# A GRU with a projection on one core: the start-up's biases, first gate sums and program position rearranged

## The edit

The biases are loaded as 128 rows of 12 values, one row a partition, behind `h0` instead of ahead of it. One VectorE transpose of 32 by 32 blocks, from an input that repeats each value 32 times, spreads them, and a copy puts them in order. ScalarE copies bias sums of r, z and n into the PSUM banks of steps 0 and 1; the input products of r and z of these two steps are accumulated there directly (`direct_product`), and only the n part goes through `take_inputs`. The first group of x comes in two halves, the weights `w_hz` in two halves on two queues, and `w_out` no longer waits for the first half of `w_ih`. `addr_align` puts the first instruction of TensorE's part at slot 4 of a block of 256 instruction slots.

```diff
+FETCH, FIRST_SLOT = 256, 4
+WARM = 2
...
-            load_x(0, 0)
+            load_first_x(0, s_x[0])
             sp.dma_start(wi[:, 0].rearrange("p j n -> p (j n)"), w_ih[:, 0, :]).then_inc(s_wi[0], 16)
             sp.dma_start(wh[:, 0].rearrange("p j n -> p (j n)"), w_hh[:, 0, :]).then_inc(s_wh[0], 16)
-
-            sp.wait_ge(s_wi[0], 16)
+            sp.dma_start(wh_z[:, 0].rearrange("p j n -> p (j n)"), w_hz[:, 0, :]).then_inc(s_wz[0], 16)
+            load_first_x(1, s_xb)
             sp.dma_start(wt[:, :, :], w_out).then_inc(s_wo, 16)
...
-            act.dma_start(bias_row[:, :], gate_biases.rearrange("j a n -> a (j n)")).then_inc(s_bias, 16)
             act.dma_start(h_init[:, :], h0).then_inc(s_h0, 16)
+            act.dma_start(bias_cols[:, :], gate_biases.rearrange("j a (p k) -> (j a p) k", p=B)).then_inc(s_bias, 16)
...
-            act.wait_ge(s_flags, 6)
-            act.wait_ge(s_inputs, 1)
-            seed(0)
+            act.wait_ge(s_flags, 2 * GATES)
+            act.wait_ge(s_gbias, 2)
+            for i in range(2):
+                act.activation(ps_sums[i], gate_bias[:, 1:, :], ACT.Copy).then_inc(s_seed, 1)
...
+            def direct_product(t, parts):
+                for c in parts:
+                    if t == 0:
+                        pe.wait_ge(s_wi[c], 16)
+                    x = x_in[:, t, c, :]
+                    tiles(ps_r[t], x, wi[:, c], BW, 2 * BW)
+                    tiles(ps_z[t], x, wi[:, c], 2 * BW, 3 * BW)
+                    done = tiles(input_bank(t)[:, 0:BW], x, wi[:, c], 0, BW, start=c == 0, stop=c == 1, seeded=False)
+                    if c == HALVES - 1:
+                        done.then_inc(s_gi, 1)
...
-            spread_biases()
+            pe.addr_align(FETCH, offset=FIRST_SLOT, max_nops=0)
...
             for _ in range(WARM):
                 keep_warm()
-            input_product(0, 0, 0)
-
-            pe.wait_ge(s_spread, 1)
-            set_flags(ps_gates[BIAS_BANK[0]][:, BIAS_BANK[1], :])
-            input_product(1, 1, 0)
+            pe.wait_ge(s_x[0], 16)
+            pe.wait_ge(s_seed, 1)
+
+            direct_product(0, (0,))
+            pe.wait_ge(s_seed, 2)
+            direct_product(1, (0,))
+            direct_product(0, (1,))
+            direct_product(1, (1,))
...
+            dve.wait_ge(s_bias, 16)
+            dve.transpose(bias_turned[:, :, :].rearrange("p k e -> p (k e)"),
+                          bias_cols[:, :].unsqueeze(2).to_broadcast([P, BIASES // B, B])).then_inc(s_biasp, 1)
             dve.wait_ge(s_biasp, 1)
-            dve.tensor_copy(biases[:, :, :, :].rearrange("p i g e -> p (i g e)"), ps_biases).then_inc(s_spread, 1)
+            dve.tensor_copy(biases[:, :, :, :].rearrange("p i g e -> p (i g e)").rearrange("p (e k) -> p e k", e=B),
+                            bias_turned[:, :, :].rearrange("p k e -> p e k")).then_inc(s_biasp, 1)
```

More of the change, by code:

```diff
@@ L52 @@
 BIASES = 2 * GATES * BW
-WARM = 1
-BIAS_BANK = 1, 1
+DIRECT = 2
+FETCH, FIRST_SLOT = 256, 4
+WARM = 2
 def gru_projection_kernel(nc, xT, x_rows, h0, w_ih, w_hh, w_hz, gate_biases, w_out, b_out, y_rows):
@@ L91, in gru_projection_kernel @@
         hT = sb("hT", [P, HALVES, RING, B])
-        bias_row = ctx.enter_context(nc.sbuf_tensor("bias_row", [1, BLOCKS * BIASES], F32))
+        bias_cols = sb("bias_cols", [P, BIASES // B])
+        bias_turned = sb("bias_turned", [P, BIASES // B, B])
         biases = sb("biases", [P, 2, GATES, BW])
-        gate_bias = sb("gate_bias", [P, GATES, BW])
+        gate_bias = sb("gate_bias", [P, GATES + 1, BW])
         inputs = sb("inputs", [P, 2, GATES + 1, BW, 2])
@@ L113, in gru_projection_kernel @@
         ps_r, ps_z, ps_n = ([g[:, k, :] for g in ps_sums] for k in range(GATES))
-        ps_biases = ps_all[BIAS_BANK[0]][:, BIAS_BANK[1], 2 * BW:]
         ps_in = pb("ps_in")[:, 0:GATES * BW]
@@ L122, in gru_projection_kernel @@
         s_wh = [sem(f"s_wh{c}") for c in range(HALVES)]
-        s_wz = sem("s_wz")
+        s_wz = [sem(f"s_wz{c}") for c in range(HALVES)]
         s_wo = sem("s_wo")
@@ L127, in gru_projection_kernel @@
         s_biasp = sem("s_biasp")
-        s_spread = sem("s_spread")
         s_obias = sem("s_obias")
@@ L136, in gru_projection_kernel @@
         s_gbias = sem("s_gbias")
+        s_xb = sem("s_xb")
         s_gi = sem("s_gi")
@@ L182, in store, with load_first_x @@
                 sp.dma_start(y_rows[bass.ds(g * P, P), :], y[:, slot, :]).then_inc(s_stored, 16)
-            load_x(0, 0)
+            def load_first_x(part, signal):
+                steps = slice(part * GROUP // 2, (part + 1) * GROUP // 2)
+                sp.dma_start(x_in[:, steps, :, :].rearrange("p t c b -> p (t c b)"),
+                             xT[:, part * GROUP // 2 * BW:(part + 1) * GROUP // 2 * BW]).then_inc(signal, 16)
+            load_first_x(0, s_x[0])
             sp.dma_start(wi[:, 0].rearrange("p j n -> p (j n)"), w_ih[:, 0, :]).then_inc(s_wi[0], 16)
             sp.dma_start(wh[:, 0].rearrange("p j n -> p (j n)"), w_hh[:, 0, :]).then_inc(s_wh[0], 16)
-            sp.wait_ge(s_wi[0], 16)
+            sp.dma_start(wh_z[:, 0].rearrange("p j n -> p (j n)"), w_hz[:, 0, :]).then_inc(s_wz[0], 16)
+            load_first_x(1, s_xb)
             sp.dma_start(wt[:, :, :], w_out).then_inc(s_wo, 16)
@@ L223, in _ @@
         def _(act):
-            act.dma_start(bias_row[:, :], gate_biases.rearrange("j a n -> a (j n)")).then_inc(s_bias, 16)
             act.dma_start(h_init[:, :], h0).then_inc(s_h0, 16)
+            act.dma_start(bias_cols[:, :], gate_biases.rearrange("j a (p k) -> (j a p) k", p=B)).then_inc(s_bias, 16)
             act.dma_start(wi[:, 1].rearrange("p j n -> p (j n)"), w_ih[:, 1, :]).then_inc(s_wi[1], 16)
             act.dma_start(wh[:, 1].rearrange("p j n -> p (j n)"), w_hh[:, 1, :]).then_inc(s_wh[1], 16)
-            act.dma_start(wh_z[:, :].rearrange("p c j n -> p c (j n)"), w_hz).then_inc(s_wz, 16)
+            act.dma_start(wh_z[:, 1].rearrange("p j n -> p (j n)"), w_hz[:, 1, :]).then_inc(s_wz[1], 16)
             act.wait_ge(s_const, 1)
@@ L249, in step @@
                                    ACT.Tanh).then_inc(s_addends[c], 1)
-                if not peeled(t, T - 1):
+                if not (known_below(t, DIRECT - 1) or peeled(t, T - 1)):
                     act.wait_ge(s_inputs, t + 2)
-                    if not known_below(t, 1):
-                        act.wait_ge(s_u, t)
+                    act.wait_ge(s_u, t)
                     seed(s + 1)
@@ L261, in step @@
                     act.wait_ge(s_obias, 16)
-                    act.wait_ge(s_flags, 7)
+                    act.wait_ge(s_flags, 2 * GATES + 1)
                     seed_y()
@@ L288, in input_product @@
             def input_product(t, s, rounds):
-                if s % GROUP == 0:
+                if peeled(t, GROUP // 2):
+                    pe.wait_ge(s_xb, 16)
+                elif s % GROUP == 0:
                     pe.wait_ge(s_x[s // GROUP % 2], 16 * (rounds + 1))
-                if not known_below(t, 2):
+                if peeled(t, 2):
+                    pe.wait_ge(s_inputs, 1)
+                else:
                     pe.wait_ge(s_inputs, t)
                 for c in range(HALVES):
-                    if known_below(t, 1):
-                        pe.wait_ge(s_wi[c], 16)
                     done = tiles(input_bank(t), x_in[:, s % RING, c, :], wi[:, c], 0, GATES * BW,
@@ L305, in hidden_product @@
                         pe.wait_ge(s_wh[c], 16)
-                    if c == 0:
+                    if c == 0 and not known_below(t, 1):
                         pe.wait_ge(s_seed, t + 1)
@@ L312, in hidden_product @@
                 done.then_inc(s_rn, 1)
-                if known_below(t, 1):
-                    pe.wait_ge(s_wz, 16)
                 for c in range(HALVES):
+                    if known_below(t, 1):
+                        pe.wait_ge(s_wz[c], 16)
                     done = tiles(ps_z[s % 2], old[:, c], wh_z[:, c], 0, BW)
@@ L363, in step @@
                         done.then_inc(s_yp, 1)
[L365 to L371, removed]
             def keep_warm():
                 pe.matmul(ps_y, zeros[:, 0:P], zeros[:, :], start=True, stop=True, skip_group_check=True)
+            pe.addr_align(FETCH, offset=FIRST_SLOT, max_nops=0)
             pe.wait_ge(s_const, 1)
[L378 to L383, removed]
-            spread_biases()
+            for i in range(2):
+                set_flags(ps_gates[i][:, GATES - 1, :])
+                set_flags(ps_r[i])
+                set_flags(ps_z[i])
             for _ in range(WARM):
                 keep_warm()
-            input_product(0, 0, 0)
-            pe.wait_ge(s_spread, 1)
-            set_flags(ps_gates[BIAS_BANK[0]][:, BIAS_BANK[1], :])
-            input_product(1, 1, 0)
+            pe.wait_ge(s_x[0], 16)
[5 more added lines that the diff above has]
+            direct_product(1, (1,))
             for t in range(FLAG_STEP + 1):
```

(23 more changed lines are left out.)

## What the kernel has to compute

```python
def cell(h, x):                       # B = 32 rows, T = 32 steps, D = 256, float32
    gi = x @ W_ih + b_ih              # 256 -> 768
    gh = h @ W_hh + b_hh
    i_r, i_z, i_n = jnp.split(gi, 3, axis=-1)
    h_r, h_z, h_n = jnp.split(gh, 3, axis=-1)
    r = jax.nn.sigmoid(i_r + h_r)
    z = jax.nn.sigmoid(i_z + h_z)
    n = jnp.tanh(i_n + r * h_n)
    h_new = (1.0 - z) * n + z * h
    return (h_new, h_new)
hs = scan(cell, initial_state, xs)    # one step after the other
scale = jnp.mean(jnp.abs(weight))
w_t = jnp.clip(jnp.round(weight / (scale + EPS)), -1.0, 1.0)
w_ste = weight + (w_t * scale - weight)
y = x + einsum('bsi,oi->bso', hs, w_ste) + bias
```

## Baseline

| quantity | value |
|---|---|
| time, median of 3 runs (range) | 83.19 us (83.1 to 83.86) |
| the profiled execution's own time | 83.53 us |
| its span | 81.6 us |
| TensorE, VectorE, ScalarE busy | 83%, 75%, 47% of the span |
| granted TensorE clock | full in all 40 slices |
| h_init, second in ScalarE's queue | issued at 1.30 us |
| w_ih, second half | issued at 1.71 us, waited for until 7.18 us |
| VectorE adds the two biases of r and z | 0.29 us |
| bias waits before the copy out of PSUM | VectorE idle 3.84 us, the copy at 5.19 us |
| start of the hidden products of steps 0, 1, 7, 8, 9 | 9.99, 12.10, 25.36, 27.46, 29.73 us |

### Profiler output for the unedited kernel

The page is one execution under the profiler, slowest core; times in us unless marked ns, Lnnn a source line. Parts: engine busy times, 40 slices in busy tenths (PEclk is TensorE's granted clock), DMA queues, the critical chain, the costliest instruction groups (busy, mean ns, idle before and its releaser), DMA issues.

```text
span 81.6 us, 5188 instructions
## 1 busy us (share of the span) xinstructions
PE 67.6 (83%) x2130; PEld 44.9 (55%) x2130; DVE 61.2 (75%) x319; ACT 38.0 (47%) x172; POOL 0.2 (0%) x4
## 2 busy tenths in 40 slices
PE   4999978978997799679977997799878997797640
PEld 4722656656565466456555664566556655565510
DVE  2043187999997789888898889788988797779760
ACT  0420175555456445644465556555564446444600
POOL 0000000000000000000000000000000000000000
PEclk9999999999999999999999999999999999999999
DMA  0899300400025000500051005000422001100202
GB/s 23 205 384 402 97 8 0 137 0 12 0 77 155 5 8 11 183 8 0 0 160 37 0 0 164 29 0 0 124 74 59 0 13 66 57 0 8 68 2 63
DMA packets 4986, 5.38 MB, mean 66 GB/s; under 512 B 1037, under 2 KB 4205, under 8 KB 4974
## 3 DMA queue, kind: packets, MB, share of 16 engines
q1 hardware_dynamic: 4396, 4.26, 17.2%
q10 hardware_dynamic: 578, 0.96, 3.2%
HBM read 4.17 MB, written 1.05 MB: 64 GB/s over the span
## 4 chain that ended last, share of the span: by engine, by line
PE 45%; DVE 35%; DMA 7%; ACT 5%; issue 3%; ACTq 1%
PE ps_gates L284 23%; DVE n_pre L435 11%; PE ps_in L284 11%; PE ps_y L321 9%; DVE states L449 9%; DMA wi<-w_ih 7%; DVE addends L442 6%; ACT inputs L243 5%; DVE hT L452 4%; PE ps_y L284 2%; DVE inputs L417 2%; DVE wt L482 1%; DVE w_delta L479 1%; DVE w_ternary L474 1%; PE ps_gates L334 1%
## 5 line engine op out<-in xcount | busy, mean ns | idle before, releaser
L284 PE MATMUL ps_gates<-wh,hT 128*32 128x64 f32 x992 | 21.3, 224 | 9.6 <-DVE hT L452 9.2
L284 PEld LDWEIGHTS ps_gates<-wh,hT 128*32 128x32 f32 x992 | 16.1, 109 | 20.5 <-DVE hT L452 17.8
L284 PE MATMUL ps_in<-wi,x_in 128*32 128x192 f32 x496 | 26.7, 332 | 0.1
L435 DVE TENSOR_TENSOR_SCAN n_pre<-ps_gates,inputs 128x64 f32<-128x64 f32 x64 | 15.1, 277 | 9.5 <-ACT inputs L243 8.3
L243 ACT ACTIVATE inputs<-ps_gates 128x64 f32<-128x64 f32 x32 | 7.4, 233 | 24.8 <-PE ps_gates L284 24.8
L284 PEld LDWEIGHTS ps_in<-wi,x_in 128*32 128x32 f32 x496 | 13.7, 111 | 3.4 <-DMA wi<-w_ih 0.8
L449 DVE TENSOR_TENSOR_SCAN states<-factors,addends 128x64 f32<-128x64 f32 x64 | 15.2, 279 | 0.0
L248 ACT ACTIVATE addends<-n_pre 128x32 f32<-128x32 f32 x64 | 13.3, 233 | 0.6 <-DVE n_pre L435 0.4
L236 ACT ACTIVATE ps_gates<-inputs 128x192 f32<-128x192 f32 x32 | 10.8, 337 | 4.2 <-PE ps_gates L334 4.2
L284 PE MATMUL ps_gates<-wh_z,hT 128*32 128x64 f32 x496 | 12.6, 219 | 0.0
L417 DVE TENSOR_TENSOR inputs<-ps_in,gate_bias 128x192 f32<-128x192 f32 x31 | 10.6, 341 | 1.4 <-PE ps_in L284 1.4
(11 more groups left out here) (45 smaller groups left out, 21.0 us busy)
## 6 DMA issues: line engine op xcount, KB each, us to landing
x_in<-xT SPq DMA_DIRECT2D x8, 128.0 KB, 2.5
x_res<-x_rows SPq DMA_DIRECT2D x8, 128.0 KB, 2.3
y_rows<-y SPq DMA_DIRECT2D x7, 128.0 KB
wi<-w_ih SPq DMA_DIRECT2D x1, 384.0 KB, 3.8
wi<-w_ih ACTq DMA_DIRECT2D x1, 384.0 KB, 5.4
wh<-w_hh SPq DMA_DIRECT2D x1, 256.0 KB, 5.2
wh<-w_hh ACTq DMA_DIRECT2D x1, 256.0 KB, 5.4
wh_z<-w_hz ACTq DMA_DIRECT2D x1, 256.0 KB, 5.6
```

The source lines that it names most:

```text
L284: done = pe.matmul(bank[j * B:(j + 1) * B, :], stationary, w[:, j, c0:c1], start=start, stop=stop, tile_position=(0, j * B), skip_group_ch ...
L435: dve.tensor_tensor_scan(n_pre[:, half, :].rearrange("p e k -> p (e k)"), ps_gates[s % 2][:, GATES - 1, c * BW:(c + 1) * BW], inputs[:, s ...
```

## Forecast, written ahead of the run

A chain of 32 unchanged steps bounds the kernel from about 10 us; step 0's first sigmoid moves from 10.51 to about 9.8 us, 0.7 earlier, with 0.1 either way for stalls: 82.4 us, range 81.6 to 83.1.

## On the chip

The edit cost 1.4% of the run time.

The changed kernel took 84.53 us (median of 4 runs, 84.02 to 84.8) against 83.53 us for the kernel before beside it (median of 4, 83.1 to 84.44): ratio 1.0142, 95% interval 1.0087 to 1.0196. It is slower by about 1 us; a gain of 0.8 us was forecast, and the time lies above the stated range.

A forecast was written before the change was run, and what follows sets the result against it.

The forecast's parts named there:

- the small stalls of the steps: In the steps: program position shifts only these, like step 8's first product, 0.83 us against 0.69; 0.1 us allowed.
- The path: Start-up to step 0's first sigmoid: direct products wait for seeds, these for biases; sigmoid 0.7 us earlier.
- the sum: Start-up: biases at 4.6, first seed 6.6, four half products at 0.72 each and the r product; sigmoid about 9.8 us.
- The prediction's rival: Start-up and steps: biases at 5.2, idle TensorE, start-up pace, two or three more stalls; 83.5 us; slower by over 1%: 0.06.
- by the weights alone: Start-up after w_ih's second half lands: two half products, about 1.44 us, and the r product; sigmoid near 9.1 us.

## Looking back

### Why the prediction was wrong

**The main cause: the position of TensorE's program costs 1.3 us in steps 3 to 10.** The prediction said that the position could only shift the small stalls of the steps, and allowed 0.1 us for it. That step failed. In the changed kernel TensorE stands still inside the input products of steps 5, 7 and 9 (idle 0.34 and 0.90 us in the last two), one pause for every 256 instructions; steps 3 to 10 took 18.81 us against 17.52 before. Step 9 lost 1.11 us of this (3.20 for 2.09) and step 5 0.34; the pause of step 7 cost nothing (2.10 us before and after), since TensorE waited 0.54 us for the new state there anyway. Which part of the change does this was settled by exchanging the positions, that is, by giving each kernel's loop the place that the other's has within a block of 256 instruction slots:

| kernel | step 3 starts | steps 3 to 10 | step 11 to the end | span |
|---|---|---|---|---|
| before | 16.47 | 17.52 | 47.6 | 81.6 |
| changed | 16.34 | 18.81 | 47.5 | 82.7 |
| before, its loop put where the changed kernel's stands | 17.60 | 18.79 | 47.6 | 84.0 |
| changed, its loop where that of before stands (slot 206) | 18.16 | 17.80 | 47.5 | 83.5 |
| the same, one warming matmul (of zeros, ahead of the direct products) more | 17.53 | 17.63 | 47.5 | 82.7 |
| changed, without the alignment | 15.70 | 20.48 | 47.6 | 83.8 |

The times are those of one profiled execution each. The column of steps 3 to 10 follows the slot of the loop: 18.79 and 18.81 us at the one, 17.52, 17.63 and 17.80 at the other, whichever start-up stands ahead of it. With the alignment taken out, the pauses moved by 15 matmuls into the n products, with 0.82, 1.20 and 0.60 us, and those steps took 20.48 us. So the rearranged start is not what makes the loop slower. Whether leaving out the alignment is better or worse is not shown: the four executions took 83.71 to 86.71 us, one of them less than any of the changed kernel (84.02 at the least), and only one, of 85.79 us, has a trace. The times don't confirm a better place either: the changed kernel with its loop at the old place took 85.67 us, and its trace shows a pause of 2.60 us at a crossing in the start.

That the pauses are waits for instructions is read from the trace: one packet of 16 KB per block in the instruction queue q8, in the changed kernel at 24.7 and 28.7 us, each ahead of a pause that ends 2.4 to 2.9 us after the packet's start (27.09 and 31.58); and none between 35 and 70 us, while the loop repeats without pauses. The Trainium skill, "Runtime: NRT & Kernel Launch", section "Instruction fetch mechanics", says that instructions are fetched in blocks of 16 KiB, 256 instructions, which agrees with these packets; it calls the cost of a crossing "mostly hidden", and here it is not, with up to 1.20 us at one crossing in the loop and 2.60 us at one in the start.

Why the position of before pays almost nothing can be read from the same traces. Counted by TensorE's instructions, the eleven pauses of more than 0.3 us in the five other traces lie at whole multiples of 256 from each other within their kernel, and each ends 2.3 to 2.9 us after the start of a packet. The changed kernel comes to the three places of its pauses 1.7 to 2.2 us after a packet's start, which is too early. The kernel before comes to its places between 14 and 37 us 2.8 to 3.3 us after one (packets at 11.5, 15.9, 20.2, 24.9, 29.0 and 33.0 us), and goes on; its one small pause, 0.14 us in step 8, is at the place that it reaches soonest. The border is not sharp: the changed kernel passes its next place, at 35.75 us, without a pause, 2.2 us after a packet's start. The packets of the kernel before start 0.9 to 1.4 us after the crossing before them; where a pause follows, in the other kernels, it is 1.1 to 2.9 us. What delays a packet was not isolated.

**The start: forecast 0.7 us earlier, measured 0.13.** The path was right, and most of its prices: direct products behind seeds do take the flag matmuls and half a product off it. The biases landed at 4.63 us (forecast 4.6), the first seed was done at 6.63 (6.6), the four half products took 2.79 us (2.88), and the first sigmoid came at 9.99 us against 10.53 (9.8). Two things took the gain away.

First, the sum stopped at the first sigmoid, and priced the r product (0.29 us; it took 0.48 up to the sigmoid) at the pace that step 0 had before. But n and z follow, and step 0 now ran slowly: r and n took 1.11 us against 0.69, z 0.68 against 0.40, so that step 1 started only 0.13 us earlier (11.97 for 12.10). The granted clock reads 1.00 (the level of 2.4 GHz) in these stretches, so it doesn't show this pace. The prediction's rival laid the slow pace to TensorE standing idle ahead of the direct products, here 0.89 us; the runs don't settle this. With TensorE's program at slot 206 the same products began after 0.18 us of idle time and ran at full pace from the second group on (0.41 us for what took 0.68); without the alignment it was 0.27 us, and r and n took 1.11 us again; with a third warming matmul there was no idle time, and the products were slow up to 7.7 us all the same. Where the pace was full the start gained far more than was forecast: with slot 206 the first sigmoid came at 8.25 us, 2.3 us earlier than in the kernel before, and the crossing behind it took 2.60.

Secondly, slot 4 lies in a new block, and only in this kernel was a block of instructions fetched at 1.9 us, when the weights were being issued: the issue of the second half of w_ih took 1.80 us, 0.44 to 0.45 in all the others. The transpose of the biases started at 4.65 us there, and at 4.03 without the alignment, where step 3 started 0.77 us earlier than before. That the fetch causes the long issue is argued from their coming together.

Two smaller slips decided nothing: by the rows the sigmoid "by the weights alone" comes at 8.9 us and not 9.1, and a gain of 0.7 us from 83.19 makes 82.5 us and not 82.4.

**The way to the other side was named, and its likelihood was underrated.** The prediction's strongest rival had a slow start and two or three more small stalls and came to 83.5 us; slower by over 1% had a chance of 0.06. Much of it happened: TensorE stood idle ahead of the direct products, step 0 was slow, and three pauses came, though of 0.34 to 0.90 us, two to six times the 0.14 us from which they were priced. Its first condition did not: the biases landed at 4.63 us and not at 5.2.

### What to carry to other kernels

When a program is longer than one block of instructions (256 here), moving it is a change of its own: look for idle time of an engine that ends on "issue" inside a dense run of instructions, one block apart, in the first pass of the code, and compare two kernels stretch by stretch and not by the total. An edit that adds or removes instructions ahead of a loop moves every crossing in it, so the gain of the edit and the price of the new place must be measured apart, for instance by giving the old kernel the new place. A new place can put a crossing into the start, too, so follow every crossing and not only those of the loop. And a shorter start is only worth what the engine's pace in it allows: price the whole first step at the pace that its rows will have, not at that of the step that it replaces.

### What the runs showed that was not expected

- A crossing in step 0's z product, while the last weights were landing, was dearer than any in the loop: 2.60 us with the program at slot 206, and 2.44 us with slot 202 and a third warming matmul, with the packet at 8.7 and 9.0 us.
- After the pause of 2.60 us the granted clock fell to a mean of 0.62 from 12 to 16 us, and steps 1 and 2 took 5.52 us; after the pause of 2.44 us it stayed at 1.00, and they took 4.38. Other executions of the two kernels had it the other way round: mean clocks of 1.000 with slot 206, and of 0.979 with the third warming matmul.
- Where a block of instructions was fetched at 1.9 us, the issue of two weight DMAs was long: the one on ScalarE's queue took 1.80 us, against 0.45 with only the slot changed to 206, when that fetch was gone.
- The matmuls of the start-up ran at half the later pace (in the kernel before, 1.44 us for the 16 passes of an input product that take 0.65 later), with the granted clock at 1.00 in every slice of the page.
